# In the chunked delta-rule scan, GpSimd adds the four scaled query parts, and TensorE's attention product goes ahead of the solve

## The edit

The four scaled query parts of a half are added by GpSimd in two additions, 128 and then 64 columns wide, into a new tile `qsum`. TensorE puts that sum into PSUM with one product by the 128x128 identity, where there were eight products by 64x64 pieces of it. In each step of TensorE's order `attend` stands ahead of `solve`, and was behind it. GpSimd does one sum between every two decays. Two semaphores of an earlier stage are merged into one.

```diff
+        qsum = [take(wreg, 5376 + 128 * q, 128) for q in range(2)]
+        qtmp = take(wreg, 5632, 128)
...
-                             gwt[:, t].rearrange("p h q g e -> p h (q g e)")).then_inc(S["gw_st"], 16)
-            sp.wait_ge(S["gw_st"], 16 * TT)
+                             gwt[:, t].rearrange("p h q g e -> p h (q g e)")).then_inc(S["gw_in"], 16)
+            sp.wait_ge(S["gw_in"], 16 * TT)
...
+            def sum_queries(c, q, hh):
+
+                if not (isinstance(c, int) and c + hh == 0):
+                    pool.wait_ge(S["q_sum"], c * 4 + 2 * hh)
+                pool.wait_ge(S[f"qs_ok{hh}"], c + 1)
+                at_ = hh * 256
+                nc.gpsimd.tensor_tensor(qtmp, qss[q][:, at_:at_ + 128], qss[q][:, at_ + 128:at_ + 256], ALU.add).then_inc(S["q_sum"], 1)
+                pool.wait_ge(S["q_sum"], c * 4 + (2 * hh + 1))
+                nc.gpsimd.tensor_tensor(qsum[q][:, hh * 64:hh * 64 + 64], qtmp[:, 0:64], qtmp[:, 64:128], ALU.add).then_inc(S["q_sum"], 1)
+
+            decay_state(0, 0)
+            sum_queries(0, 0, 0)
+            decay_state(0, 1)
+            sum_queries(0, 0, 1)
+            decay_state(1, 0)
+            with pool.Fori(0, NC // 2 - 1) as i:
+                for q in (1, 0):
+                    c = i * 2 + (2 - q)
+                    sum_queries(c, q, 0)
+                    decay_state(c, 1)
+                    sum_queries(c, q, 1)
+                    decay_state(c + 1, 0)
             for hh in range(2):
-                decay_state(0, hh)
-            with pool.Fori(1, NC - 1) as c:
-                for hh in range(2):
-                    decay_state(c, hh)
-            decay_state(NC - 1, 0)
+                sum_queries(NC - 1, 1, hh)
...
-                pe.wait_ge(S[f"qs_ok{hh}"], c + 1)
-                pe.sem_inc(S["gather_go"], 1)
-                for e in range(X):
-                    g_ = hh * X + e
-                    for s_ in range(2):
-                        rows_ = slice(64 * s_, 64 * s_ + 64)
-                        nc.tensor.matmul(psum[rows_, 4 * hh + 3, 0:64], ident[rows_, 64 * s_:64 * s_ + 64], qss[r % 2][rows_, g_ * 64:(g_ + 1) * 64],
-                                         start=(e == 0), stop=False, skip_group_check=True)
+                pe.wait_ge(S["q_sum"], c * 4 + (2 * hh + 2))
+                nc.tensor.matmul(psum[:, 4 * hh + 3, 0:64], ident[:, :], qsum[r % 2][:, hh * 64:hh * 64 + 64], start=True, stop=False,
+                                 skip_group_check=True)
...
                 if before:
                     add_to_state(b, rb, ib, 1)
                     from_queries(b, rb, 0, b0)
+                    attend(b, rb, ib, 0)
                 solve(c, r, i, 0, not before)
-                if before:
-                    attend(b, rb, ib, 0)
                 from_state(c, r % 2, 1)
                 add_to_state(c, r, i, 0)
                 if before:
                     from_queries(b, rb, 1, b0)
+                    attend(b, rb, ib, 1)
                 solve(c, r, i, 1, not before)
-                if before:
-                    attend(b, rb, ib, 1)
```

More of the change, by code:

```diff
@@ L226, in build @@
             "wsm_in", "wk_in", "wq_in", "wvg_in", "cst_in", "z_mm", "z_ok", "ss_ok", "nrm_ok", "kq_ok", "kqT_mm", "kqT_ok", "kt_st0", "kt_st1",
-            "sm_mm", "lg_pre", "p_ok", "ab_pre", "ab_ok", "gw_ok", "gw_st", "gw_in", "vg_mm", "v_ok", "v_st0", "v_st1", "gt_ok", "gn_ok",
+            "sm_mm", "lg_pre", "p_ok", "ab_pre", "ab_ok", "gw_ok", "gw_in", "vg_mm", "v_ok", "v_st0", "v_st1", "gt_ok", "gn_ok",
             "dec_mm", "dec_ok", "rg_ok", "dkq_ok", "kk_mm", "w_mm", "kk_rd", "at1_ok", "d_mm", "e_ok", "lt_ok", "at_ok", "lt_st0", "lt_st1", "at_st0", "at_st1",
-            "l_in0", "l_in1", "x_ok", "x_st", "x_in0", "x_in1", "kv_in0", "kv_in1", "a_in0", "a_in1", "kqs", "wgam_ok", *(f"{x}{hh}" for x in ("ks_mm", "qs_ok", "r_ok", "u_mm", "u_ok", "up_ok", "su_mm", "sd_ok", "s_ok", "o_mm") for hh in range(2)),
+            "l_in0", "l_in1", "x_ok", "x_st", "x_in0", "x_in1", "kv_in0", "kv_in1", "a_in0", "a_in1", "kqs", "q_sum", "wgam_ok", *(f"{x}{hh}" for x in ("ks_mm", "qs_ok", "r_ok", "u_mm", "u_ok", "up_ok", "su_mm", "sd_ok", "s_ok", "o_mm") for hh in range(2)),
             "o_ok0", "o_ok1", "o_st0", "o_st1", "cn_a", "cn_b", "core_ok", "cT_mm", "cT_ok", "out_mm", "out_ok", "out_st0", "zeros", "dve2", "bn_std", "bn_pre")}
@@ L432, in _ @@
             nc.gpsimd.memset(accf[:, 5760:6272], 0.0).then_inc(S["zeros"], 1)
-            pool.wait_ge(S["gw_in"], 16 * 4)
+            pool.wait_ge(S["gw_in"], 16 * (TT + 4))
             with pool.Fori(0, NC // 2) as i:
@@ L866, in _ @@
                 transpose_tile(1, t)
-            pe.wait_ge(S["gw_in"], 16 * 4)
+            pe.wait_ge(S["gw_in"], 16 * (TT + 4))
             pe.wait_ge(S["ab_pre"], 2)
```

## The computation

```python
def step(S, x):
    qt, kt, vt, bt, gt = x
    S = S * jnp.exp(gt)[..., None, None]
    kv = jnp.einsum('bhk,ebhkv->ebhv', kt, S)
    delta = (vt[None] - kv) * bt[..., None]
    S = S + kt[None, :, :, :, None] * delta[..., None, :]
    ot = jnp.einsum('bhk,ebhkv->ebhv', qt * scale, S)
    return (S, ot)
_, o = jax.lax.scan(step, S0, xs)
o = jnp.moveaxis(o, 0, 2)
core = jnp.einsum('ble,eblhv->blhv', w_full, o)
```

## Where the time went without the edit

| what | us |
|---|---|
| profiled execution, its span | 1387.96, 1386.1 |
| a stretch of eight steps in the scan, 1180.00 to 1203.36 | 23.36 |
| TensorE matmuls busy in it, granted clock | 23.36, 1.00 |
| TensorE weight loads busy in it | 15.90 |
| VectorE busy in it | 15.00 |
| ScalarE busy in it | 12.67 |
| GpSimd busy in it (8 decays of 1.04 each) | 8.34 |

### Profiler output for the unedited kernel

One profiled execution on the slowest core, in us unless ns is written; L12 is line 12 of the kernel. 1 busy time (PEld: TensorE's weight loads), 2 busy tenths in 40 slices (PEclk: granted clock), 3 DMA queues, 4 the chain that ended last, 5 costly groups with the idle time before them and its releaser, 6 DMA issues. The chain is left out here.

```text
span 1386.1 us, 28307 instructions
## 1 busy us (share of the span) xinstructions
PE 1216.6 (88%) x8982; PEld 582.6 (42%) x8982; DVE 845.6 (61%) x1500; ACT 512.6 (37%) x1211; POOL 468.4 (34%) x506
## 2 busy tenths in 40 slices
PE   6899999999999689999999994888960399999989
PEld 3333333333333234444444542554420166666654
DVE  4455666666666300545445393888999756666676
ACT  1144555555445301212222244663110155555531
POOL 1277777777777300000000000542211133333310
PEclk9999999999999889999999997777985599999999
DMA  5488888888888432000000223675132134444411
GB/s 186 153 255 258 271 255 256 260 270 256 264 268 257 142 147 96 26 0 1 0 0 31 91 59 46 139 178 145 40 104 45 77 76 81 77 78 75 77 32 67
DMA packets 214507, 178.11 MB, mean 128 GB/s; under 512 B 159935, under 2 KB 175551, under 8 KB 214434
## 3 DMA queue, kind: packets, MB, share of 16 engines
q1 hardware_dynamic: 187266, 90.38, 23.8%
q0 software_dynamic: 25920, 84.96, 20.0%
q10 hardware_dynamic: 1248, 1.91, 0.4%
HBM read 147.91 MB, written 26.64 MB: 126 GB/s over the span
## 5 line engine op out<-in xcount | busy, mean ns | idle before, releaser
L426 POOL DMA_INDIRECT arena<-P_scratch,arena x324 | 309.7, 956 | 112.1 <-issue 81.4
L738 PE MATMUL psum<-arena 128*128 128x512 f32 x648 | 309.0, 616 | 22.0 <-DVE arena L1115 15.3
L500 ACT ACTIVATE arena<-arena 128x512 f32<-128x512 f32 x324 | 201.9, 630 | 200.0 <-DVE arena L1115 195.6
L1115 DVE TENSOR_TENSOR arena<-psum,arena 128x512 f32<-128x512 f32 x324 | 215.1, 689 | 97.2 <-DMA arena<-P_scratch,arena 52.1
L738 PEld LDWEIGHTS psum<-arena 128*128 128x128 f32 x648 | 113.9, 191 | 219.6 <-DVE arena L1115 119.3
L459 POOL TENSOR_TENSOR arena<-accT,arena 128x512 f32<-128x512 f32 x79 | 82.3, 1043 | 200.5 <-DVE accT L1377 150.2
L921 PE MATMUL psum<-accT,arena 64*32 64x256 f32 x1280 | 56.8, 397 | 69.5 <-DVEq L1347 68.2
L807 PE MATMUL psum<-arena 128*128 128x512 f32 x240 | 108.0, 593 | 0.6 <-ACT arena L519 0.6
L812 PE MATMUL psum<-arena,hT 128*128 128x512 f32 x240 | 107.9, 592 | 0.0
L637 ACT ACTIVATE accT<-psum,arena 128x64 f32<-128x64 f32 x320 | 74.5, 315 | 76.7 <-PE psum L921 76.7
L432 POOL MEMSET accT<- 128x512 f32 x1 | 0.5, 524 | 296.1 <-DVE xt L1185 296.1
(11 more groups left out here) (208 smaller groups left out, 1703.1 us busy)
## 6 DMA issues: line engine op xcount, KB each, us to landing
arena<-ea_T SPq DMA_DIRECT2D x27, 768.0 KB, 6.0
arena<-P_scratch,arena POOLq DMA_INDIRECT x324, 3.8
L_scratch<-arena SPq DMA_DIRECT2D x40, 128.0 KB, 2.3
A_scratch<-arena SPq DMA_DIRECT2D x40, 128.0 KB, 1.7
arena<-KV_scratch SPq DMA_DIRECT2D x20, 256.0 KB, 2.9
accT<-X_scratch SPq DMA_DIRECT2D x80, 64.0 KB, 2.1
accT<-A_scratch SPq DMA_DIRECT2D x80, 64.0 KB, 2.5
arena<-wih_T SPq DMA_DIRECT2D x1, 3072.0 KB
```

The lines of the kernel that those rows point to most:

```text
L426: nc.gpsimd.indirect_dma_start(pg[:, k % PGN, :], None, P_dram, bass.IndirectOffsetOnAxis(ap=srci[:, k:k + 1], axis=0)).then_inc(landed[k ...
L500: nc.scalar.activation(rl[:, k % RLN, :], pg[:, k % PGN, :], ACT.Relu).then_inc(S["relu_ok"], 1)
L738: nc.tensor.matmul(psum[:, k % RB, :], ea[:, k // LAST % 2, (k % LAST) * TP:(k % LAST + 1) * TP], a["w1e"], start=True, stop=True).then_in ...
L1115: nc.vector.tensor_tensor(pg[:, slot, :], psum[:, k % RB, :], pg[:, slot, :], ALU.add)\
```

## On the chip

About level: a run takes 0.45% less time than it did.

The changed kernel takes 1381.15 us (median, 1378.5 to 1385.06), the kernel before 1387.9 us beside it. The ratio is 0.9955, with a 95% interval of 0.9947 to 0.9963: 6.75 us faster, where 17 us were forecast. The profiled execution's span went from 1386.1 to 1379.9 us.

A forecast was written before the change was run, and what follows sets the result against it. TensorE was taken to bound the scan at 2.92 us a step; after the change a loop through VectorE's update sets 2.70 us, so 0.22 us over 79 to 80 steps gives 17 us: 1371 us, range 1362 to 1381.

The forecast's parts named there:

- TensorE bounds the scan: In the scan, TensorE was taken as busy for all 23.36 us of eight half-chunk steps, 2.92 us a step.
- the loop through the update: Scan: solve start to update 0.83 us, update 0.42, release 0.1, add 0.59, query product 0.27, attention product 0.49; 2.70 a step.
- The query sum costs 0.63 us: In each scan step, the old query sum was charged the time from its start to the solve's, 0.63 us.
- The new product costs 0.27 us: The one product replacing the query sum on TensorE: 191 ns weight load plus 77 ns for 64 columns, some 0.27 us.
- The add is released about 0.1 us after the update: Between VectorE's update and TensorE's next add to state, an estimated release of about 0.1 us.
- 79 to 80 steps give the gain, 0.22 us each: Over the whole scan, 0.22 us saved in each of 79 to 80 steps gives 17 us.
- GpSimd has room for the additions: GpSimd's two additions a step, at 0.65 us each beside 1.04 us, make 2.35 us and fit into 2.70.
- The slower way: Full-array product waits for quadrant products to drain and costs 0.63 us; step 3.06 us, kernel 1399 us; slower chance 0.04.

## Afterwards

### Why the gain came, and why it was smaller than forecast

The forecast was 1371 us, in a range of 1362 to 1381 us. Measured were 1381.15 us, 6.75 us faster than before where 17 were expected. The direction was right, and the time lies outside the range, just above its upper end.

**The main cause of the outcome** is that the kernel before was not held by TensorE's work, and that the change moved it from one loop to another of nearly the same length, from a step of 2.918 us to one of 2.865. The loop that set the step before is: state product, two operations of VectorE that form the residual, solve, attention product, next state product; in the trace its round is 2.89 us. The query sum isn't in it. With the new sum alone and the old order the kernel took 1388.84 us, no change (ratio 1.0005, 0.9995 to 1.0015), and TensorE idled for about 0.2 us ahead of each solve. The change also moves the attention product ahead of the solve. This takes it out of that loop and puts it into another one: solve, update, add to state, query product, attention product, next solve. With the order alone and the old sum the kernel took 1396.37 us, 9 us slower. Only the two together gain, because the shorter query product is a part of the second loop. With the old sum in it a step took 2.969 us; with the new product the steps take 2.78 and 2.94 us in turn, mean 2.865. With half of the attention product behind the solve, and the same work on every engine, a step took 2.684 us and the kernel 1373.14 us, which shows that the length of the loops sets the step.

The steady steps account for 4.2 of the 6.75 us. The rest comes from shorter gaps in the first steps of the scan, which no part of the forecast foresaw: luck, and without it the time would have been further above the range.

Point by point:

- *TensorE bounds the scan, as it is busy in all of 23.36 us.* This step failed. The run with the new sum alone has TensorE idle and is no faster. The busy time only hid that the solve was not ready. The size of the gain was not missed by this step: the forecast took the old step, 2.92 us, from the trace and the new one from the loop through the update. The Trainium skill (Perfetto Trace Analysis, "Tensor Engine Instruction (MATMUL, LD_WEIGHTS)") says that the end of a TensorE instruction in a profile is an estimate from its size. That fits with this case: in the kernel before, groups whose records last 0.66 to 0.68 us follow each other at 0.49 to 0.63 us, so they cover gaps between them.
- *The query sum costs 0.63 us, the distance to the solve.* This failed too. With the solve moved away the old sum held the next group off for 0.52 us. The rest was the wait for the residual.
- *The new product costs 0.27 us, from a weight load of 191 ns and 64 columns.* The size was off: 0.37 us from its start to that of the next group. The real saving is 0.52 - 0.37 = 0.15 us and not 0.36. In the step only 0.10 us of it arrives (2.969 us with the old sum in the same order, 2.865 with the product), because the attention product behind it costs 0.51 us instead of 0.46. The Trainium skill (TensorEngine Tiling (Array Packing), "Key Properties") says that a change of the array's tiling mode drains TensorE. The product uses the whole array between groups that use parts of it, so a drain on either side would fit the 0.10 us that were missed and the 0.05 us of the attention product, but no run here measures it by itself.
- *With the attention product ahead of the solve, the loop through the update sets the step, at 2.70 us.* The mechanism was right and its sum too small. Measured were 0.78 us from solve to update instead of 0.83, the update at 0.42 as read, the add at 0.59 as read, the query product at 0.37 instead of 0.27 and the attention product at 0.51 instead of 0.49: 2.78 us with a release of 0.11 us.
- *The add is released about 0.1 us after the update.* This held in half 1 of the heads, with 0.11 us. In half 0, whose add has one more wait ahead of it, for the load of the keys, it was 0.26 us, which adds 0.08 us to the mean step. With that wait given to half 1 too, both halves took 0.26 to 0.27 us, the step was 2.949 us and the kernel took 1388.73 us. Without it in either half both took 0.10 us and the step was 2.786 us, though the kernel still took 1381.97 us.
- *79 to 80 steps give the gain, 0.22 us each.* The steady step gained 0.053 us, 4.2 us in all. A step took 2.78 + 0.08 = 2.86 us instead of 2.70. The terms of the sum that were mis-sized most are the query product, by 0.10 us, and the release of the add, by 0.08 us in the mean. Another 3.1 us came, in the two traces, from the first 24 steps, where the kernel before has longer gaps in TensorE's issue.
- *GpSimd has room for the additions.* Right: 0.46 and 0.32 us beside a decay of 1.04 make 1.82 us of a step of 2.865, no engine waits for them, and VectorE's 256-column operations stayed at 425 ns beside them.
- *The slower way*, in which the whole-array product costs as much as the sum did, did not come about: 0.37 us against 0.52.

### What to carry to other kernels

An engine that the profile shows as fully busy can still be waiting: before counting on its work, follow one dependency round from start to start (here 0.83 + 0.42 + 0.04 + 0.43 us from the state product to the end of the residual) and compare it with what lies between on the busy engine. When two loops run through one engine in a fixed order, moving a group out of one loop puts it into the other, and a split of the group (half ahead, half behind) can be worth more than either place. The distance between two groups is a cost of the first only if the second was ready; an order in which it surely is gives the real figure.

### What the runs showed of the hardware that was not expected

- A third wait ahead of a group of TensorE's products, for a semaphore that had always been reached before, moved the group's start from 0.10 to 0.11 us after the end of VectorE's operation to 0.26 to 0.27 us after it, in whichever half of the heads it stood. The step went from 2.786 us (no such wait) through 2.865 (in one half) to 2.949 us (in both). By which way it costs this stays open.
- In the first 17 steps of the scan TensorE stops in the middle of a group with nothing waited for, 0.94 us in the kernel before and 1.57 us in the one with a wait less. What the first 24 steps take above 24 steady ones, the start at the lower clock (granted 0.50, 1.2 GHz) included, went from 1.1 to 6.6 us among the seven traces, with no relation to what was changed. It is as large as the effects sought here, so steps were compared over steady stretches beside the kernels' times.
- The kernels' times say that each kernel has its own share of this, execution after execution. The median less 79 steady steps is 1154.8 and 1155.8 us for the two kernels with 1.2 and 1.1 us in their traces, 1157.4 us for the kernel before with 4.1, and 1159.3 to 1161.9 us for the four with 4.9 to 6.6. The cause was not sought. TensorE goes through eight steps that are written out and then through a loop of eight, so the 17 steps are those in which its code is mostly run for the first time. From 1095 to 1170 us the queues that the profile calls "instruction" moved 10 to 12 packets in each trace, and at most one in the 150 us behind. That fits with waits for code, but no run shows it.
